# A mixture of experts whose closing pass over all tokens becomes work inside the experts

**Trace summary.** The page is one execution under the profiler, slowest core; times in us unless marked ns, Lnnn a source line. Parts: engine busy times, 40 slices in busy tenths (PEclk is TensorE's granted clock), DMA queues, the critical chain, the costliest instruction groups (busy, mean ns, idle before and its releaser), DMA issues. The chain is left out here.

```text
span 2629.3 us, 34896 instructions
## 1 busy us (share of the span) xinstructions
PE 2249.1 (86%) x10455; PEld 1788.7 (68%) x10455; DVE 1676.0 (64%) x3061; ACT 1004.4 (38%) x1673; POOL 1038.4 (39%) x1269
## 2 busy tenths in 40 slices
PE   7998999999999212999999999999999999999500
PEld 3487777777776102888887878878878878888400
DVE  6573655655555683766766676767667766766365
ACT  4562322322322102444444444444444444444133
POOL 5612554554554403342533344333515332431144
PEclk9999999999999555999999999999999999999855
DMA  8974443334331105676777777776766776778298
GB/s 290 329 247 164 138 145 136 135 139 143 133 116 51 42 15 89 117 128 110 122 125 124 116 118 133 124 122 119 133 103 119 126 123 111 121 134 172 73 325 329
DMA packets 402462, 370.77 MB, mean 141 GB/s; under 512 B 47184, under 2 KB 314464, under 8 KB 396160
## 3 DMA queue, kind: packets, MB, share of 16 engines
q1 hardware_dynamic: 371408, 316.04, 51.0%
q0 software_dynamic: 19456, 34.63, 7.9%
q10 hardware_dynamic: 11440, 18.10, 1.9%
HBM read 265.21 MB, written 103.46 MB: 140 GB/s over the span
## 5 line engine op out<-in xcount | busy, mean ns | idle before, releaser
L1344 PE MATMUL bank<-e_xet,e_w 128*128 128x512 f32 x3072 | 740.2, 391 | 55.2 <-DVE e_xet L1482 46.4
L1344 PE MATMUL bank<-e_w,e_hr 128*128 128x512 f32 x3072 | 740.4, 391 | 3.9 <-DVE e_hr L1464 3.8
L1344 PEld LDWEIGHTS bank<-e_xet,e_w 128*128 128x128 f32 x3072 | 579.2, 189 | 177.9 <-issue 57.3
L1344 PEld LDWEIGHTS bank<-e_w,e_hr 128*128 128x128 f32 x3072 | 573.7, 188 | 125.5 <-DVE e_hr L1464 6.7
L1589 POOL DMA_INDIRECT e_xe<-xn,e_idx_part x256 | 324.0, 1266 | 475.6 <-issue 436.2
L1412 ACT ACTIVATE e_h<-bank,b 128x512 f32<-128x512 f32 x256 | 176.4, 689 | 729.8 <-issue 471.7
L1464 DVE TENSOR_TENSOR e_hr<-e_h,e_hr 128x512 fp32r<-128x512 f32 x256 | 175.4, 685 | 374.4 <-ACT e_hr L1414 374.1
L777 PE MATMUL bank<-m_xt,w_in 128*128 128x512 f32 x1536 | 374.0, 399 | 6.1 <-DVE m_xt L960 6.1
L777 PEld LDWEIGHTS bank<-m_xt,w_in 128*128 128x128 f32 x1536 | 288.3, 189 | 74.2 <-DVE m_xt L960 6.3
L1405 ACT CAST e_w<-e_w1t 128x512 fp32r<-128x512 f32 x256 | 158.2, 618 | 128.7 <-DVE e_w2t L1451 128.7
L777 PE MATMUL bank<-w_out,m_yr 128*128 128x512 f32 x768 | 189.5, 403 | 2.4 <-DVE m_yr L1016 2.2
(11 more groups left out here) (238 smaller groups left out, 2413.0 us busy)
## 6 DMA issues: line engine op xcount, KB each, us to landing
e_w1n<-in_L_ffn_fc_weight_dram SPq DMA_DIRECT2D x256, 256.0 KB, 7.1
e_w2n<-in_L_ffn_fc_weight_dram SPq DMA_DIRECT2D x256, 256.0 KB, 8.0
raw<-decay SPq DMA_DIRECT2D x16, 1088.0 KB, 6.6
acc<-m_zero SPq DMA_DIRECT2D x16, 1056.0 KB, 5.3
f_ac<-acc SPq DMA_DIRECT2D x16, 1056.0 KB, 8.1
xg<-in_L_attn_x_dram SPq DMA_DIRECT2D x16, 1024.0 KB, 7.9
x_turned<-at_in SPq DMA_DIRECT2D x16, 1024.0 KB, 4.9
at_in<-x_turned SPq DMA_DIRECT2D x16, 1024.0 KB, 5.3
```

Of the source, the lines that this page charges most:

```text
L1344: ins = pe.matmul(bank, w, m, start=first_mm and n == 0, stop=last_mm and n == len(ops) - 1)
```

**Timings so far.**

| | before |
|---|---|
| median of 3 runs | 2627.54 us |
| the profiled execution's span | 2629.3 us |
| TensorE matmul busy (PE) | 2249.1 us, 86% |
| VectorE busy (DVE) | 1676.0 us, 64% |
| ScalarE busy (ACT) | 1004.4 us, 38% |
| GpSimd busy (POOL) | 1038.4 us, 39% |
| DMA traffic | 370.77 MB, mean 141 GB/s |

**Reference program.**

```python
def ffn(x, norm_weight, router_weight, router_bias, fc1_weight, fc1_bias, fc2_weight, fc2_bias):
    ...                                            # xn = RMS-normed x * norm_weight; N = 8192, d = 512
    logits = xn @ router_weight.T + router_bias
    probs = jax.nn.softmax(logits, axis=-1)
    _, idx = jax.lax.top_k(logits.T, top_k)        # 16 experts, each takes its 512 best tokens
    xe = xn[idx]
    h = jnp.einsum('ecd,efd->ecf', xe, fc1_weight) + fc1_bias[:, None, :]
    h = jax.nn.gelu(h, approximate=False)
    y = jnp.einsum('ecf,edf->ecd', h, fc2_weight) + fc2_bias[:, None, :]
    gates = jnp.take_along_axis(probs.T, idx, axis=1)
    flat_idx = idx.reshape(-1)
    contrib = (y * gates[:, :, None]).reshape(-1, d)
    output = jnp.zeros((n_tokens, d), dtype=x.dtype).at[flat_idx].add(contrib)
    gate_sums = jnp.zeros((n_tokens, 1), dtype=x.dtype).at[flat_idx].add(gates.reshape(-1, 1))
    assigned = gate_sums > 0
    output = jnp.where(assigned, output / jnp.where(assigned, gate_sums, 1.0), output)

x = x + layernorm(mixer(layernorm(x)))             # this is "x1" in the kernel
x = x + layernorm(ffn(layernorm(x)))
```

**Change tried.** The DRAM tensors x1, probs and acc become one tensor `rows`: for each token first x1 (512 values) and its 16 gate probabilities, and then the accumulator (512 values) and the sum of the gates. Each expert gathers its tokens' whole rows of 4,224 bytes, adds its gated output on chip, and writes the accumulator half back by an indirect DMA that doesn't add. During the next expert the kernel takes the moments of these rows, normalises them, adds x1 and scatters them into the output. A token with several experts is so written several times, and its last expert leaves the final row. The mixer stores x1 twice, in `rows` and in the output, for the tokens that no expert takes. The last expert's rows are normalised after its last matmul. `finish` and its prefetch of x1 go.

```diff
-ACCW = D + 16
+PART = D + 16
...
-        self.x1 = nc.dram_tensor("x1", [N, D], F32)
-        self.probs = nc.dram_tensor("probs", [N, E], F32)
-        self.acc = nc.dram_tensor("acc", [N, ACCW], F32)
+        self.rows = nc.dram_tensor("rows", [N, 2, PART], F32)
...
 # mixer, SyncE, for each group of 512 tokens
-                        sp.dma_start(x1v[group - 1], v[:]).then_inc(x1_out, 16)
+                        sp.dma_start(outv[group - 1], v[:]).then_inc(x1_out, 16)
+                        sp.dma_start(x1v[b, g - 1] if g > 0 else x1v[b - 1, GT - 1], v[:]).then_inc(x1_out, 16)
...
 # experts, ScalarE, at f = 8 to 11 of the next expert
+            def normalise(e, j, t):
+                need(act, scaled, e + 1, started)
+                need(act, given, 16 * CT * e, started)
+                act.activation(done[:, t], both[:, j, t, PART:PART + D], ACT.Identity, bias=small[:, 7, t:t + 1],
+                               scale=small[:, 5, t:t + 1]).then_inc(normed, 1)
...
 # experts, VectorE
-            def add_bias(e, j):
-                need(dve, gp_in, 16 * CT * (e + 1), started)
-                dve.tensor_copy(gate[:, j], gp[:, j, :, e]).then_inc(gate_ready, 1)
+            def gates(e, j):                                 # at f = 5
+                need(dve, rows_in, 16 * CT * (e + 1), started)
+                dve.tensor_copy(gate[:, j], both[:, j, :, D + e]).then_inc(gate_ready, 1)
+                need(dve, gate_ready, e + 1, started)
+                dve.tensor_tensor(both[:, j, :, PART + D], both[:, j, :, PART + D], gate[:, j], ALU.add).then_inc(gate_summed, 1)
+            def add_bias(e, j, t):                           # two at f = 5, two at f = 10
+                dve.scalar_tensor_tensor(both[:, j, t, PART:PART + D], b2[:, j], gate[:, j, t:t + 1],
+                                         both[:, j, t, PART:PART + D], ALU.mult, ALU.add).then_inc(biased_acc, 1)
+            def add_share(e, j, t):                          # at the end of the expert
+                n = CT * e + t
+                need(dve, biased_acc, n + 1, started)
+                dve.wait_ge(y_done, n + 1)
+                dve.scalar_tensor_tensor(both[:, j, t, PART:PART + D], c.bank[t][:], gate[:, j, t:t + 1],
+                                         both[:, j, t, PART:PART + D], ALU.mult, ALU.add).then_inc(y_read, 1)
+            def moments_of(e, j, tiles):                     # at f = 1 and 2 of the next expert
+                for t in tiles:
+                    need(dve, y_read, CT * e + t + 1, started)
+                    dve.bn_stats(six[:, t], both[:, j, t, PART:PART + D]).then_inc(moments, 1)
+                ...
                 for t in range(CT):
-                    n = CT * e + t
-                    dve.wait_ge(y_done, n + 1)
-                    need(dve, share_ready, n - CT + 1)
-                    dve.tensor_tensor(yb[:, t], c.bank[t][:], b2[:, j], ALU.add).then_inc(y_read, 1)
...
 # experts, GpSimd; fetch keeps its 16 gathers of xn and loses the 4 of probs
+            def rows_of(e, j):
+                need(pool, acc_out, 16 * CT * e, started)
+                need(pool, summed, CT * (e - 1), started)
                 for t in range(CT):
                     at = bass.IndirectOffsetOnAxis(ap=idx[:, j, t:t + 1], axis=0)
-                    pool.indirect_dma_start(out=gp[:, j, t], out_offset=None, in_=c.probs.ap(), in_offset=at,
-                                            bounds_check=N - 1).then_inc(gp_in, 16)
+                    pool.indirect_dma_start(out=both[:, j, t], out_offset=None, in_=whole_rows, in_offset=at,
+                                            bounds_check=N - 1).then_inc(rows_in, 16)
+            def write_acc(e, j):
+                ...
+                    pool.indirect_dma_start(out=half_rows, out_offset=at, in_=both[:, j, t, PART:2 * PART], in_offset=None,
+                                            bounds_check=2 * N - 1).then_inc(acc_out, 16)
+            def scalars(e, j):
+                ...                                          # as in finish, for 4 tiles at once
+            def give(e, j, t):
+                need(pool, summed, CT * e + t + 1, started)
+                at = bass.IndirectOffsetOnAxis(ap=idx_row[:, t:t + 1], axis=0)
+                pool.indirect_dma_start(out=of, out_offset=at, in_=done[:, t], in_offset=None,
+                                        bounds_check=N - 1).then_inc(given, 16)
+            def add_x1(e, j):
+                need(pool, given, 16 * CT * e, started)
+                for t in range(CT):
+                    need(pool, normed, CT * e + t + 1, started)
+                    pool.tensor_tensor(done[:, t], done[:, t], both[:, j, t, 0:D], ALU.add).then_inc(summed, 1)
+                    give(e, j, t)
...
             def pair(i):
                 for j in range(2):
                     e = 2 * i + j
-                    if not (isinstance(e, int) and e == 0):
-                        give(e - 1, 1 - j)
+                    if not first(e):
+                        write_acc(e - 1, 1 - j)
+                    rows_of(e, j)
+                    if not first(e):
+                        scalars(e - 1, 1 - j)
                     if not final(e):
                         fetch(e + 1, i + j, 1 - j)
+                    if not first(e):
+                        add_x1(e - 1, 1 - j)
             peeled(pool, PAIRS, pair)
-            give(E - 1, 1)
-
-
-def finish(nc, c, of, x1):
-    ...
+            last_scalars(1)
```

More of the change, by code:

```diff
@@ L126, in mixer_moe @@
                 norm_weight, router_weight, router_bias)
-        mixer(nc, c, xf, b_out)
+        mixer(nc, c, xf, b_out, of)
         c.mixer_weights.close()
         c.routing(ctx)
-        x1_ring = ctx.enter_context(nc.sbuf_tensor("x1_ring", [P, RING, GT, D], F32))
         choose(nc, c, fc1_bias)
-        experts(nc, c, fc1_weight, fc2_weight, fc2_bias, x1_ring)
-        finish(nc, c, of, x1_ring)
+        experts(nc, c, fc1_weight, fc2_weight, fc2_bias, of)
 class Core:
@@ L673, in _, with mixer @@
             peeled(pe, S // 2, conv)
-def mixer(nc, c, xf, b_out):
+def mixer(nc, c, xf, b_out, of):
     with ExitStack() as ctx:
@@ L1086, in _ @@
             sp.wait_ge(probs_ready, 1)
-            by_tile = c.probs.ap().rearrange("(j g p) e -> p g j e", g=G, p=P)
+            by_tile = c.rows.ap()[:, 0, D:PART].rearrange("(j g p) e -> p g j e", g=G, p=P)
             for g in range(G):
@@ L1240, in _, with experts @@
             own.then(dve.tensor_copy(c.pos_lo[:], flat(pos_d)))
-def experts(nc, c, fc1_weight, fc2_weight, fc2_bias, x1_ring):
+def experts(nc, c, fc1_weight, fc2_weight, fc2_bias, of):
     with ExitStack() as ctx:
@@ L1260, in experts @@
         b2 = sb("e_b2", [P, 2, D])
-        yb = sb("e_yb", [P, CT, D])
-        share = sb("e_share", [P, CT, ACCW])
+        both = sb("e_both", [P, 2, CT, 2 * PART])
+        done = sb("e_done", [P, CT, D])
+        six, mv, small = sb("e_six", [P, CT, 6]), sb("e_mv", [P, CT, 2]), sb("e_small", [P, 10, CT])
+        idx_row, idx_acc = sb("e_idx_row", [P, CT], U32), sb("e_idx_acc", [P, CT], U32)
         part_no = sb("e_part_no", [P, 1])
@@ L1435, in pair @@
                             token_heads(e + 1, 1 - j, f - GATHERED)
+                        if not first(e) and NORMED_AT <= f < NORMED_AT + CT:
+                            normalise(e - 1, 1 - j, f - NORMED_AT)
             peeled(act, PAIRS, pair)
@@ new lines, in keep_index @@
+            def keep_index(e, j):
+                need(dve, given, 16 * CT * e, started)
+                dve.tensor_copy(idx_row[:], idx[:, j])
+                dve.tensor_scalar(idx_acc[:], idx[:, j], 2.0, 1.0, ALU.mult, ALU.add).then_inc(idx_kept, 1)
+            def moments_of(e, j, tiles):
+                for t in tiles:
+                    need(dve, y_read, CT * e + t + 1, started)
+                    dve.bn_stats(six[:, t], both[:, j, t, PART:PART + D]).then_inc(moments, 1)
+                if CT - 1 in tiles:
+                    need(dve, moments, CT * (e + 1), started)
+                    need(dve, scaled, e, started)
+                    for t in range(CT):
+                        ins = dve.bn_aggr(mv[:, t], six[:, t])
+                    ins.then_inc(stats, 1)
@@ new lines, in last_rows @@
+            def last_rows(j):
+                e = E - 1
+                for t in range(CT):
+                    add_share(e, j, t)
+                    dve.wait_ge(y_read, CT * e + t + 1)
+                    dve.bn_stats(six[:, t], both[:, j, t, PART:PART + D]).then_inc(moments, 1)
+                    dve.wait_ge(moments, CT * e + t + 1)
+                    dve.bn_aggr(mv[:, t], six[:, t]).then_inc(stats, 1)
+                dve.wait_ge(given, 16 * CT * e)
+                for t in range(CT):
+                    dve.wait_ge(scaled, e + t + 1)
+                    dve.tensor_scalar(done[:, t], both[:, j, t, PART:PART + D], mv[:, t, 0:1], small[:, 5, t:t + 1],
```

(102 more changed lines are left out.)

51 lines of the change are left out of this document (30 added, 21 removed).

**Outcome.** The edit saved 3.9% of the run time.

The kernel takes 2525.38 us after the change (median of 4 runs, 2521.91 to 2529.1) beside 2629.73 us before (median of 4 runs, 2626.62 to 2635.43). The ratio is 0.9609, with a 95% interval from 0.9592 to 0.9625, so the change makes the kernel about 104 us faster.

What follows compares the result with a forecast made beforehand. The prediction took TensorE to bound the experts and the DMA engines the closing pass. From 2627.5 us, minus 143 (closing pass), plus 10 (experts) and 4 (mixer's second store), it reached 2499 us, range 2482 to 2532 us.

Steps and rivals of the forecast that it cites:

- the large term: End of the kernel: removing the closing pass takes away about 143 us, with an estimated 18 us left after the last matmul.
- the cost in the experts: Experts: some gathered rows come late, 0.6 us for each expert, 10 us in all; other added work fits in free time.
- The second store of x1 in the mixer: Mixer: storing 16.8 MB a second time costs perhaps 4 us, mostly in its drain.
- one narrow place: GpSimd's order in each expert: accumulator written, landed, then 2.16 MB of rows gathered before VectorE's step 5; 0.6 us each.
- The strongest way to end slower: Experts: VectorE, and TensorE with it, waits some 10 us each for rows, 160 us in all, 2645 us; slower: 0.04.

**Why the prediction was right, and where it was 26 us short.**

The prediction said 2499 us, from 2482 to 2532 us, and faster with a chance of 0.95. The time was 2525.38 us after 2629.73 us before. The direction and the large term were right by their mechanism. That the time also fell inside the range was in part luck: the cost in the experts was put at 10 us and was 37.5 us, by causes that the prediction didn't have, and the time ended 7 us below the upper end.

**The main cause of the outcome.** The closing pass over all 8192 tokens is gone. It ran after the last matmul, with no matmul beside it. From VectorE's last subtraction for the tails of the hidden units (what is left of their values after rounding, and the last input that TensorE waits for) to the end the kernel took 165.3 us before and 23.4 us after, 141.9 us less. The experts, into which that work moved, grew by 37.5 us, from 1422.8 to 1460.3 us. The two leave 104.4 us; the medians differ by 104.35 us. The two profiled executions differ by 108.3 us, since in the second one the experts also began 3.9 us earlier. Such a difference needs no cause in the change: in six kernels with the same code up to there the experts began between 1037.2 and 1041.1 us.

**Removing the pass gives 143 us: right, with 141.9 us measured.** It was counted from the last matmul (161 us behind it before, an estimated 18 us after). 19.4 us followed it in the profile after.

**The second store of x1 in the mixer costs 4 us: no cost shows.** The store of the last xn was issued at 862.53 us after and at 864.19 us before, between 862.5 and 864.9 us in all six kernels with the second store, and at 862.68 us in another one without it. The mixer's stretch has the same matmul time at 148 GB/s as at 122 GB/s.

**The experts pay 10 us: this is the step that failed, with 37.5 us measured.** The prediction argued from free time: VectorE had 28 us free in 89 us, and ScalarE and GpSimd "have room too". Its 10 us stood for one narrow place, the gathered rows of x1 and accumulator, which VectorE wants at step 5 of an expert's 16. This place wasn't narrow: the rows had landed 23.2 us into the expert at the latest, and VectorE first read them 27.5 us into it or later, without a wait for them. What the runs showed in its place has three parts:

- *GpSimd's addition of x1, 20.8 us.* With this addition alone cut to 16 of 512 columns the kernel took 2501.62 us instead of 2525.38 us, and the experts 20.8 us less. GpSimd's time was free, but the addition holds VectorE: 42 VectorE operations with two SBUF sources were stretched by 41 us together, and all of them ended 0.56 us after the addition. With it cut none was. Put into the kernel before, which has no such meeting in its experts, 60 additions without any transfer made it 50 us slower (2679.37 us). The Trainium skill, "SBUF — State Buffer", section "Who interferes with whom", states that a VectorE instruction with two SBUF inputs contends with a GpSimd instruction that reads SBUF, through a read port that the two share. By that rule the transposes, with one input, should run through, and the trace agrees: the 41 that overlap an addition took 0.66 to 0.71 us.
- *The gather of whole rows, about 12 us.* With rows of half the bytes the kernel took 2512.58 us and the experts 12.4 us less. The 2.16 MB move while the weights and the index list, by which the next expert's tokens are gathered, use the same DMA engines. VectorE's operation on that list started 30.4 us into an expert instead of 28.8 us, and again at 28.8 us with half the bytes. So the next tokens land late, VectorE stands before their transpose in step 11 of 16, and the tail of the hidden units behind it, which TensorE waits for, comes late: TensorE's gaps there are 19.7 us in all, 4.6 us in the kernel before and 6.3 us with half the bytes. This part isn't independent of the first: 8 of these 15 subtractions were also stretched by an addition, and 3 with half the bytes. With the rows gathered late in the expert instead, the list was in time, but 10 were stretched and the time was 2523.32 us.
- *VectorE's own added work, about 8 us.* With bias additions and moments on 16 columns the kernel took 2517.06 us. It was counted as free because it fits into the mean free time. The free time isn't where the work is put.

Alone, the three add up to 41 us and overlap a little. TensorE also pays some us behind its waits: its granted clock goes to 0.5 for 3.4 us, six times in the experts instead of once. One such stretch was measured: 24 matmuls behind a wait took 7.34 us, where 24 at full clock took 5.73 us, so a fall costs about 1.6 us and the five further ones about 8 of the 37.5 us (an estimate from this one stretch); they are inside the three parts above, not beside them.

The strongest way to end slower, 10 us lost in every expert to rows that share the DMA engines with the weights, had the right kind of traffic and less than a tenth of its size: 12.4 us over 15 experts are about 0.8 us each.

**What stays open.** TensorE's waits without a releaser at the five turns of the loop grew from 8.8 to 14.5 us, and were 7.9 us with the addition cut. By what path isn't shown, and the additions by themselves don't do it: put into the kernel before, they left these waits at 6.3 us. The sizes of the three parts come from one profiled execution each, and by the medians of the device times they are 24, 13 and 8 us. No run took all three parts away at once.

**What to carry to other kernels.**

A pass that runs alone at the end is worth moving under a stage that another engine bounds: here 142 us went and 37.5 us came back. But free time of an engine isn't a price of zero, and the mean busy share doesn't tell the price. Look at what the moved operation holds: here a two-source addition on GpSimd meets two-source work on VectorE. A place where VectorE does one-source work or waits should be cheaper, as the transposes ran through; no run here tried such a place. And when one small transfer, like an index list, shares a queue's engines with bulk rows, look at when its consumer starts before and after.

**What was not expected of the hardware.**

- A VectorE operation with two SBUF sources that meets a GpSimd addition isn't slowed in part but held until it ends: 0.96 to 2.32 us instead of about 0.68 us, and always 0.56 us past the end of the addition. In 21 of 42 cases VectorE's record starts up to 0.49 us ahead of GpSimd's, and it is VectorE that is held all the same, for 1.85 to 2.32 us; GpSimd's 60 additions all took 1.27 to 1.32 us. Only the three operations that were 0.60 us ahead ran through. The Trainium skill, "SBUF — State Buffer", section "SBUF: two separate sides", states that whichever of the two starts first gets the shared ports for its whole instruction. By the recorded starts the trace doesn't agree in these 21 cases.
- It goes the other way too, and the kernel before showed it in its closing pass: there GpSimd's small operations that began during VectorE's two-source subtractions L1669 were the ones held. In this timeline of the kernel before L1700 and L1702 took 0.59 and 0.62 us, with medians of 0.19 and 0.20 us over the pass, and ended 0.05 and 0.06 us after one of the four subtractions:

```profile
2499.37 2.81 DVE L1669 TENSOR_TENSOR x_ring<-x_ring,f_ac 128x512 f32<-128x512 f32 x4 [1.69 <-ACT f_ac L1720]
...
2500.23 0.59 POOL L1700 TENSOR_SCALAR f_small<-f_small 128x4 f32<-128x4 f32 x1
2500.91 0.62 POOL L1702 TENSOR_TENSOR f_small<-f_small,f_mv 128x4 f32<-128x4 f32 x1
```

- Additions back to back hold VectorE through the whole burst. Four took 4.03 us in the kernel before with additions, a VectorE operation behind their start up to 4.91 us, and 15 of 17 held operations were the one that TensorE waits for. 38.6 us of stretch became 50 us of time.
- 1 MB of output rows scattered in each expert made no difference that could be measured (2501.64 us with 64 bytes a row and ScalarE's pass thin as well, 2501.62 us with 2,048 bytes), while 1.1 MB less of rows gathered early was worth 13 us. So the size of a transfer doesn't tell its price. Whether time or direction makes the difference isn't shown: the same rows gathered late gave 2523.32 us.
